# Loading the next pair's keys and values in 16 parts instead of two large loads

### What is the reference?

```python
x = L0_attn_query                                  # (4, 4096, 1024)
n = layernorm(x)                                   # no weights, eps 1e-5
q = einsum('bnd,hde->bhne', n, Wq) / sqrt(64)      # 16 heads of 64
k = einsum('bmd,hde->bhme', n, Wk)
v = einsum('bmd,hde->bhme', n, Wv)
attn = softmax(einsum('bhne,bhme->bhnm', q, k))
out = einsum('bhnm,bhme->bnhe', attn, v)
x = x + (swapaxes(out, -1, -2).reshape(B, N, 1024) @ Wp + bp)
n = layernorm(x)
g = softmax(n @ gate_w + gate_b)                   # 8 experts
g = where(g >= 0.1, g, 0); g = g / sum(g)          # sum 0 is taken as 1
x = x + sum(g[:, e:e+1] * (n @ expert_w[e] + expert_b[e]) for e in range(8))
```

### What does the change do?

The two loads of a pair (all keys 2 MB, all values 2 MB) become 16 loads of 256 KB, keys and values in turn, each of 512 tokens. Part 4*qb + i waits for tP of block B's step 8*i. The loads of the output projection's weights move from the head of a block to behind its second part. The first eight residual tiles each get a threshold of tP of their own, eight steps apart. TensorE waits for 16 increments of 16 (256) in place of 2 (32) before a pair's first scores.

```diff
@@ -340,23 +340,32 @@
                         stored(g0 + 11)
                         first_pair(tb, dP7)
             stored(NG - 1)
+
+            def next_pair(p, i):
+
+                b, (o, z) = p % 2, divmod(i, 2)
+                if z == 0:
+                    e.dma_start(kb[b][:, :].rearrange("p (z n) -> p z n", z=2)[:, :, o * TB:(o + 1) * TB],
+                                Kd[p, :, :, o * TB:(o + 1) * TB]).then_inc(dKV[b], 16)
+                else:
+                    e.dma_start(values_of(b, o * 4, o * 4 + 4),
+                                Vd[p, :, o * 4:(o + 1) * 4, :].rearrange("p c (h f) -> p (c h) f", h=2)).then_inc(dKV[b], 16)
+
+
+            e.wait_ge(tG, NG)
             for B in range(NB):
                 p, qb = divmod(B, NQB)
-                if qb == 0 and p + 1 < NP:
-                    if p == 0:
-                        e.wait_ge(tG, NG)
-                    else:
-                        e.wait_ge(tP, NQB * NCH * p)
-                    e.dma_start(kb[(p + 1) % 2][:, :].rearrange("p (z n) -> p z n", z=2),
-                                Kd[p + 1, :, :, :]).then_inc(dKV[(p + 1) % 2], 16)
-                    e.dma_start(values_of((p + 1) % 2, 0, NCH),
-                                Vd[p + 1, :, :, :].rearrange("p c (h f) -> p (c h) f", h=2)).then_inc(dKV[(p + 1) % 2], 16)
-                if 8 <= B < 24:
-                    i = B - 8
-                    if i >= 1:
-                        e.wait_ge(vWp, i)
-                    c, h = divmod(i, 2)
-                    e.dma_start(wpst[:, :], wp[c * 128:(c + 1) * 128, h * TB:(h + 1) * TB]).then_inc(dWp, 16)
+                for i in range(4):
+                    if p + 1 < NP:
+                        if B + i > 0:
+                            e.wait_ge(tP, B * NCH + 8 * i)
+                        next_pair(p + 1, 4 * qb + i)
+                    if 8 <= B < 24 and i == 1:
+                        w = B - 8
+                        if w >= 1:
+                            e.wait_ge(vWp, w)
+                        c, h = divmod(w, 2)
+                        e.dma_start(wpst[:, :], wp[c * 128:(c + 1) * 128, h * TB:(h + 1) * TB]).then_inc(dWp, 16)
                 if B + 2 < NB:
                     q_block(B + 2)
 
@@ -364,8 +373,8 @@
             def res_tile(t):
                 e.dma_start(acc[:, t * D:(t + 1) * D], xin[t * 128:(t + 1) * 128, :]).then_inc(dR[t // 8], 16)
 
-            e.wait_ge(tP, NQB * NCH * (NP - 1))
             for t in range(8):
+                e.wait_ge(tP, NQB * NCH * (NP - 1) + 8 * t)
                 res_tile(t)
             e.wait_ge(tP, NS)
             for t in range(8, NT):
@@ -486,7 +495,7 @@
                         if p == 0:
                             e.wait_ge(dP0, 32 * (NTB - 1))
                         else:
-                            e.wait_ge(dKV[p % 2], 32 * ((p - 1) // 2 + 1) if p % 2 else 32 * (p // 2))
+                            e.wait_ge(dKV[p % 2], 256 * ((p + 1) // 2))
                 if n == NCH - 4:
                     e.wait_ge(dP7, 32)
                 k, q = kb[p % 2], qb_[B % 2]
```

### Where does the old version spend its time?

The page is one execution under the profiler, slowest core; times in us unless marked ns, Lnnn a source line. Parts: engine busy times, 40 slices in busy tenths (PEclk is TensorE's granted clock), DMA queues, the critical chain, the costliest instruction groups (busy, mean ns, idle before and its releaser), DMA issues.

```text
span 3974.9 us, 97838 instructions; the slowest of 8 cores (3958.9 to 3974.9 us)
## 1 busy us (share of the span) xinstructions
PE 3911.5 (98%) x42448; PEld 2172.0 (55%) x42448; DVE 1904.0 (48%) x2274; ACT 1392.1 (35%) x1620; POOL 0.2 (0%) x4
## 2 busy tenths in 40 slices
PE   7999999999999999999999999999999999999999
PEld 3444444446767666666666665554444444444444
DVE  5322223217878788878888886442232221122211
ACT  3211111116777777777777774110000000000000
POOL 0000000000000000000000000000000000000000
PEclk9999999999999999999999999999999999999999
DMA  6222223312010201101010011010000100001011
GB/s 192 69 70 77 70 66 79 85 54 58 8 50 11 58 22 47 48 21 56 13 53 8 8 51 62 4 34 22 22 22 30 30 27 22 22 30 30 19 53 51
DMA packets 121321, 174.27 MB, mean 44 GB/s; under 512 B 16938, under 2 KB 84650, under 8 KB 120004
## 3 DMA queue, kind: packets, MB, share of 16 engines
q1 hardware_dynamic: 120900, 168.01, 14.6%
HBM read 117.65 MB, written 50.33 MB: 42 GB/s over the span
## 4 chain that ended last, share of the span: by engine, by line
PE 98%; issue 1%; DVE 0%; ACT 0%; DVEq 0%; DMA 0%; ACTq 0%
PE psS L496 18%; PE psP L408 13%; PE psP L410 13%; PE psP L409 13%; PE psO L518 7%; PE psG L408 7%; PE psG L409 7%; PE psG L410 7%; PE psO L522 6%; PE psO L520 6%; PE psT L420 1%; PE psS L531 0%; PE psX L580 0%; PE psE L611 0%; PE psP L566 0%
## 5 line engine op out<-in xcount | busy, mean ns | idle before, releaser
L890 DVE TENSOR_TENSOR pl<-pb 128x1024 bf16<-128x1024 f32 x1024 | 1196.2, 1221 | 276.9 <-ACT pb L708 273.1
L708 ACT ACTIVATE pb<-psS,negs 128x1024 f32<-128x1024 f32 x1024 | 1086.8, 1114 | 390.7 <-PE psS L496 386.4
L518 PEld LDWEIGHTS psO<-vb,pb 128*128 128x128 bf16 x8192 | 744.7, 98 | 145.8 <-issue 145.8
L518 PE MATMUL psO<-vb,pb 128*128 128x65 bf16 x8192 | 788.3, 193 | 7.1 <-issue 7.1
L522 PE MATMUL psO<-vb,pl 128*128 128x65 bf16 x8192 | 784.3, 194 | 8.9 <-issue 8.9
L520 PE MATMUL psO<-vb,pb 128*128 128x64 bf16 x8192 | 785.4, 192 | 3.0 <-issue 3.0
L410 PE MATMUL psP<-weh,xl 128*128 128x512 bf16 x2048 | 776.2, 379 | 0.0
L409 PE MATMUL psP<-wel,xh 128*128 128x512 bf16 x2048 | 776.2, 379 | 0.0
L408 PE MATMUL psP<-weh,xh 128*128 128x512 bf16 x2048 | 776.2, 379 | 0.0
L520 PEld LDWEIGHTS psO<-vb,pb 128*128 128x128 bf16 x8192 | 749.8, 97 | 5.4 <-issue 5.0
L522 PEld LDWEIGHTS psO<-vb,pl 128*128 128x128 bf16 x8192 | 749.4, 97 | 5.5 <-issue 5.5
(11 more groups left out here) (113 smaller groups left out, 2631.0 us busy)
## 6 DMA issues: line engine op xcount, KB each, us to landing
est<-we SPq DMA_DIRECT2D x128, 256.0 KB, 2.6
Kd<-ost SPq DMA_DIRECT2D x64, 256.0 KB, 2.7
Vd<-ost SPq DMA_DIRECT2D x64, 256.0 KB, 2.3
xst<-xin SPq DMA_DIRECT2D x28, 512.0 KB, 5.2
kb<-Kd SPq DMA_DIRECT2D x7, 2048.0 KB, 10.6
vb<-Vd SPq DMA_DIRECT2D x7, 2048.0 KB, 19.3
Qd<-ost SPq DMA_DIRECT2D x32, 256.0 KB, 2.5
qb<-Qd SPq DMA_DIRECT2D x32, 256.0 KB, 3.0
```

Of the source, the lines that this page charges most:

```text
L518: e.matmul(psO[bank][:, col:col + 65], ph(b, s, t), v[:, o + 64:o + 129], start=(c == 0 and col == 0), stop=False)
L708: a.activation(pb[n % NPB].bitcast(F32)[:, :], psS[place[n % NCH]][:, :], AF.Exp, bias=negs[:, 0:1], scale=0.125).then_inc(aE, 1)
L890: v.tensor_tensor(pl[b][:, :], pb[b].bitcast(F32)[:, :], pb[b][:, 1:2048:2], ALU.subtract).then_inc(vP, 1)
```

### What were the times without the change?

| | |
|---|---|
| measured, median of 3 | 3979.23 us |
| the profiled execution | 3976.41 us |
| its span on the slowest core | 3974.9 us |
| spans of all 8 cores | 3958.9 to 3974.9 us |
| PE busy | 3911.5 us, 98% |
| DVE busy | 1904.0 us, 48% |
| ACT busy | 1392.1 us, 35% |
| mean granted clock of TensorE | 0.996 of full speed |
| mean rate of all DMA | 44 GB/s |

### What was predicted before the run?

The prediction took TensorE to bound the kernel where the change acts. From 3979 us it took 33 us for seven removed bursts and added 8 us for the small loads: 3954 us, range 3942 to 3968.

### Faster or slower?

The kernel now needs 0.98% less time.

| | before | after |
|---|---|---|
| median of 6 runs | 3978.93 us | 3945.2 us |
| ratio of the two, with its 95% interval | | 0.9902 [0.9876, 0.9929] |
| the profiled execution | 3976.41 us | 3942.93 us |
| its span on the slowest core | 3974.9 us | 3941.4 us |
| spans of all 8 cores | 3958.9 to 3974.9 us | 3937.3 to 3941.4 us |

The kernel became faster. By the medians it is 34 us; by the ratio it is 0.98% or 39 us, with 28 to 49 us in the interval, which puts the time at 0.9902 x 3979.23 = 3940 us. The forecast was 25 us and 3954 us. The ratios, the profiles and the medians of the experiments leave out the executions in which one group of four cores fell to a lower granted clock than the other.

What follows compares the result with a forecast made beforehand.

Steps and rivals of the forecast that it cites:

- What bounds the kernel: Where the change acts, TensorE bounds the kernel: busy in all 40 us of an undisturbed stretch, the other engines following.
- perhaps its own instructions: At each pair's load, 4 MB queued at once holds up something TensorE needs; 2.56 us of "issue" idle seen at 1115.34.
- The size of what is removed: Seven bursts of pair loads go, each costing TensorE 97 matmuls in the mean, 4.7 us: 33 us on the path.
- The step that failed: The 112 loads of 256 KB put in place of the bursts give back a quarter of the gain, 8 us.
- The rival: Each of the 112 parts still stalls TensorE by 0.6 us: 67 us lost against 33 won, about 4013 us; slower 0.03.
- The last part's arrival: Issued behind step 24 of a pair's last block, about six microseconds before the next scores: wait under 1 us a pair.
- The residual tiles: The first ones hardly change: the query load ahead waits for 960 steps of scores, so they still go out together.

### Why was the prediction right in direction and too small?

**What bounds the kernel.** The prediction had TensorE as the bound in the attention stage. It holds: TensorE is busy in 98% of the span before and 99% after, and all the time gained is time in which it stood still or ran slowly.

**The main cause.** TensorE's own instructions come through the same 16 DMA engines as the data. In a quiet stretch one packet of 16 KB, 251 instructions, lands every 6.1 us. While the two loads of 2 MB were in flight, instruction packets landed 8 to 12 us apart; in 8 us looked at closely the data's packets took 97% of the engines' time and no instruction packet landed. TensorE ran dry, with nothing to wait for that the profile shows ("issue" idle time), and on the slowest core each of its nine stalls of over 1 us in the seven bursts ended 1 to 4 us after a late packet. Its "issue" idle time in the attention stage was 23.5 us before and is 2.0 us after, and the mean granted clock went from 0.996 to 0.999, worth about 12 us: behind a stall of 2.56 us the granted clock was 0.50 for 2 us, 1.2 GHz in place of 2.4. The attention stage is 32.8 us shorter. The prediction only guessed that something TensorE needs was held up, "perhaps its own instructions". An added copy of 4 MB a pair from DRAM to DRAM, which touches no SBUF and which nobody waits for, shows it: the kernel took 4224.7 us, TensorE had 243 us of "issue" idle time, in one stretch of 28 us no instruction packet landed, a stall of 20 us began in it, and TensorE began again 2 to 5 us after the next packet had landed.

**The size of what is removed.** The prediction took 7 bursts at 4.7 us, from matmul counts in stretches of 40 us, 33 us in all. The attention stage became 32.8 us shorter, and six blocks with a burst had taken 4.4 us more in the mean than one without. That term was right.

**The step that failed.** It took 8 us off again, a quarter of the gain, for what the 112 small loads would still disturb. No row priced that term, and it measured nothing: a block of 512 queries takes 46.81 us with four small loads in it and 46.82 us with none, and stretches of 40 us that hold them show no idle time of TensorE. The small loads landed sooner than the 5.3 to 6.1 us that it was reckoned from, in 3.5 to 4.2 us, and alone in the queue or nearly so, and they are over within the 6.1 us from one instruction packet to the next. With the same bytes cut by partition and spread the kernel took 3944.4 us. Without the 8 us the sum is 3979 - 33 = 3946 us, against a median of 3945.2. The ratio of 0.9902 puts the time at 3940 us, just under the 3942 at which the forecast's range began; the 6 us between the two lie within the ratio's interval, and no mechanism was looked for in them.

**The rival.** A stall of 0.6 us for each small part, which would have made 4013 us, did not come. A cost of that kind appears only when parts queue behind one another: with parts of 16 partitions all issued at once the kernel took 4088.5 us, 144 us more than with the same parts spread, or 1.3 us a part. The prediction put the small loads at least 12 us apart; they are issued 10.1 to 12.3 us apart, which is still ample for loads that land in 4.

**The last part's arrival.** The prediction gave under 1 us a pair for keys and values that come late. The trace after has no wait of TensorE for them.

**The residual tiles.** The prediction said that their new thresholds change nothing, since the query load ahead of them waits for step 960. It holds: they still start together, from 2303.09 us on, and their stretch of 40 us has 773 matmuls in place of some 830. About 2.7 us are left there.

**Why neither spreading nor splitting is the whole.** With all 16 parts at once the kernel took 3958.4 us, so splitting alone gave 21 of the 34 us. With the two large loads whole but two blocks apart it took 3964.1 us, so parting them alone gave 15. With four parts at a time it took 3950.9 us. The cost of a burst grows faster than its bytes: nothing that can be seen for 256 KB, 0.2 us for 1 MB by the median, 1.4 us for 2 MB, 4.8 us for 4 MB in two large loads. Why 4 MB in small packets cost 1.9 us and in large ones 4.8 us stays partly open: packet size and how full the queue is were not told apart. What the trace shows agrees with the first: 5 us of a burst of small packets held 2626 of them and one of instructions, 8 us of a burst of large ones held 421 and none. It is not the whole: with parts of 16 partitions at once the values too went in packets under 512 B, and that was the slowest of the loads tried, with instruction packets about 12 us apart. The Trainium skill has a rule that bears on it, in "DMA: Bandwidth & Descriptors", section "Queues, rings and completion order": a DMA engine takes turns between queues by whole packets. The traces are consistent with that; no run here isolates it.

### What carries over to other kernels?

Where an unrolled stream keeps TensorE full of short matmuls, its instructions are a steady DMA load with a deadline, here 16 KB every 6.1 us, and a prefetch that nobody waits for can still stop it. Cut such a transfer into pieces and put them behind steps of the compute: pieces that landed in 3.5 to 5.2 us, within that interval, cost nothing here, and bursts of 1 MB already cost a little. An average of 44 GB/s says nothing of it, but "issue" idle time inside a stretch with a DMA share near 1 does. Check which thresholds really bind: an earlier wait in the same queue can make them idle, as for the residual tiles.

### What was not expected of the hardware?

- A copy from DRAM to DRAM took far longer than a load of the same bytes, 64.2 us for 2 MB of values against 19.3 us for the load of them behind that of the keys, and stalled TensorE for up to 28.9 us at a time.
- 256 KB of keys confined to 16 partitions landed in 16.4 us in a burst, against 5.9 us for 512 tokens over all 128 partitions; alone in the queue it was 4.1 us against 3.5 us.
- The SP queue itself is held while small-packet loads pile up: with all 16 parts issued at once one issue took 5.71 us in place of 0.52 us.
- The stalls cost more than their idle time: of 33.5 us, 12 us are the lower clock that followed them.
